# A wait for the landing of the group ahead, in the first round of gathers of a graph network

## The edit

A helper waits until the semaphore of group `g`'s slot has all the landings of that group, counted from the start of the first round. From the second group on, POOL calls it for the group ahead before it issues a group's gathers. The existing wait stays. The loops of the second and third rounds are untouched.

```diff
@@ -679,6 +679,9 @@
                 pool.wait_ge(read, count)
                 pool.memset(acc[:, :], 0.0).then_inc(s_zero, 1)
 
+            def rows_landed(g):
+                pool.wait_ge(r_land[g % NS], (g // NS + 1) * (16 * TPG))
+
             def gather_group(g, table, lists, ring):
                 for j in range(TPG):
                     pool.indirect_dma_start(ring[g % len(ring)][:, j * D:(j + 1) * D], None, table[:, :],
@@ -693,6 +696,8 @@
             for g in range(NG):
                 if g >= NEAR:
                     pool.wait_ge(s_msg[(g - NEAR) % 2], (g - NEAR) // 2 + 2)
+                if g:
+                    rows_landed(g - 1)
                 gather_group(g, xw_rows, srci, slots)
             zero_acc(n_st, NCH)
             pool.wait_ge(N1["stored"], NCH * CB + 3)
```

## What the kernel has to compute

```python
def _L0_gnn_ref(x, edge_index, edge_attr, W, edge_w, b):
    src, dst = (edge_index[0], edge_index[1])
    xw = x @ W                       # 6250 x 128
    ew = edge_attr @ edge_w          # 100000 x 128
    msg = xw[src] * ew
    out = jax.ops.segment_sum(msg, dst, num_segments=x.shape[0])
    return out + b
...
x = _layernorm(x + _L0_gnn_ref(x, edge_index, edge_attr_16, L0_gnn_W, L0_gnn_edge_w, L0_gnn_b), axis=-1)
x = _layernorm(x + _L1_gnn_ref(...), axis=-1)   # gathers ht[src, edge_types]
x = _layernorm(x + _L2_gnn_ref(...), axis=-1)   # gathers x[row], x[col]
x = _layernorm(x + _L3_gnn_ref(...), axis=-1)   # four layers of x[src]
```

## The kernel as it stood

| what | value |
|---|---|
| time of the profiled execution | 5279.44 us |
| its span | 5277.6 us |
| first gather of the first round starts | 82.1 us |
| last gather of the first round starts | 1100.8 us |
| first gather of the second round starts | 1250.5 us |
| PE, DVE, ACT, POOL busy, share of the span | 67%, 45%, 20%, 49% |
| granted TensorE clock, mean | 0.814 |

### Its profile

How to read it: one execution, slowest core, us unless ns; L and a number is a source line. 1 busy time by engine, 2 the same in 40 slices (tenths; PEclk the granted TensorE clock), 3 DMA queues, 4 the chain that set the end, 5 groups by cost and what they waited for, 6 DMA issues and landing times. The chain is left out here.

```text
span 5277.6 us, 67756 instructions
## 1 busy us (share of the span) xinstructions
PE 3517.0 (67%) x22480; PEld 2301.8 (44%) x22480; DVE 2356.4 (45%) x5073; ACT 1079.8 (20%) x2251; POOL 2572.6 (49%) x2510
## 2 busy tenths in 40 slices
PE   3877777877666666653333333357655999999997
PEld 3544444444444444442222222246652555555554
DVE  6555555544555555543444444448872131121303
ACT  1222222233111111122111111126651010010101
POOL 3777777724777777715777777743310000000001
PEclk8999999988888888865555555569986999999998
DMA  3333333334333333323444444446635767757574
GB/s 90 101 102 102 102 102 105 103 124 155 94 90 94 93 90 94 93 57 103 127 129 126 125 125 126 128 147 208 207 126 200 298 239 297 303 217 305 219 306 158
DMA packets 480910, 792.65 MB, mean 150 GB/s; under 512 B 108539, under 2 KB 281639, under 8 KB 480644
## 3 DMA queue, kind: packets, MB, share of 16 engines
q1 hardware_dynamic: 355888, 513.52, 27.8%
q0 software_dynamic: 90496, 189.62, 14.0%
q10 hardware_dynamic: 34260, 86.15, 4.2%
HBM read 597.40 MB, written 191.66 MB: 150 GB/s over the span
## 5 line engine op out<-in xcount | busy, mean ns | idle before, releaser
L1370 PE MATMUL psS<-big,xsb 128*128 128x448 f16 x2744 | 970.6, 354 | 30.5 <-DMA big<-A_rows 22.0
L1370 PE MATMUL psA<-big,xsb 128*128 128x448 f16 x2744 | 970.3, 354 | 0.0
L713 POOL DMA_INDIRECT big<-axt_rows,srci x784 | 821.6, 1048 | 265.9 <-issue 237.0
L684 POOL DMA_INDIRECT big<-xw_rows,srci x784 | 767.2, 979 | 322.9 <-issue 238.3
L684 POOL DMA_INDIRECT big<-ht_rows,reli x784 | 783.7, 1000 | 268.1 <-issue 232.5
L1142 PE MATMUL ps<-xsb 128*128 128x416 bf16 x3920 | 763.2, 352 | 0.0
L1116 PE MATMUL psS<-big 128*128 128x128 f32 x3136 | 519.6, 335 | 339.5 <-DMA big<-ht_rows,reli 336.5
L1116 PEld LDWEIGHTS psS<-big 128*128 128x128 f32 x3136 | 488.1, 245 | 415.6 <-DMA big<-ht_rows,reli 377.5
L823 ACT CAST xsb<-ps 128x416 f16<-128x416 f32 x784 | 396.0, 505 | 1202.5 <-PE ps L1142 1202.5
L1142 PEld LDWEIGHTS ps<-xsb 128*128 128x128 bf16 x3920 | 400.4, 102 | 309.1 <-issue 44.7
L1266 PE MATMUL ps<-identh,xsb 128*128 128x128 bf16 x784 | 101.4, 311 | 618.9 <-DVE xsb L1789 618.9
(11 more groups left out here) (254 smaller groups left out, 4182.2 us busy)
## 6 DMA issues: line engine op xcount, KB each, us to landing
big<-A_rows SPq DMA_DIRECT2D x112, 2744.0 KB, 15.6
A_rows<-xsb ACTq DMA_DIRECT2D x196, 416.0 KB, 2.6
xg_rows<-big SPq DMA_DIRECT2D x98, 512.0 KB, 4.0
big<-xg_rows SPq DMA_DIRECT2D x98, 512.0 KB, 3.4
ht_rows<-big SPq DMA_DIRECT2D x49, 512.0 KB, 2.6
big<-srcq_list SPq DMA_DIRECT2D x98, 256.0 KB, 4.2
big<-xw_rows,srci POOLq DMA_INDIRECT x784
big<-ht_rows,reli POOLq DMA_INDIRECT x784
```

What stands on the lines that cost most here:

```text
L684: pool.indirect_dma_start(ring[g % len(ring)][:, j * D:(j + 1) * D], None, table[:, :], bass.IndirectOffsetOnAxis(ap=lists[:, g * TPG + j: ...
L713: pool.indirect_dma_start(wide[g % NS][:, j, :], None, axt_rows[:, :], bass.IndirectOffsetOnAxis(ap=srci[:, g * TPG + j:g * TPG + j + 1], ...
L1370: m = pe.matmul(sums, xs[:, t, k, :], Aring[:, r, :, t, :], start=(t == 0), stop=(t == NB - 1))
```

## Measured

Change in run time: +4.7%.

The kernel with the change took 5522.05 us (median of 8 runs, 5517.55 to 5533.7), the kernel before 5273.38 us (median of 8). The ratio is 1.0474, with a 95% interval of 1.0462 to 1.0485: 249 us slower. The forecast was 5,418 us, slower, with a range up to 5,440 us.

What follows compares the result with a forecast made beforehand. POOL was taken to set the first round's pace, with nothing absorbing its waits: 96 groups at 1.5 us add 144 us to the kernel before (5,273 us), forecast as 5,418 us, range 5,395 to 5,440 us.

Steps and rivals of the forecast that it cites:

- What set the pace: First round, 82 to about 1,104 us: POOL sets the pace at 10.15 us a group; nothing absorbs the added wait.
- The landing: First round: a group's rows land within about 2.6 us of its last gather's start; 2.55 us was used.
- perhaps 0.2 us slower to wake: POOL's start after the landing wait: 0.2 us later than DVE's, making a group's last step 2.75 us, not 1.25.
- The step that was left out: First round, steps between a group's other gathers: no growth forecast; only the last step grows, by 1.5 us.
- 96 stops of 1.5 us: First round: waits ahead of the second and third group hide almost wholly; 96 groups remain, 144 us in all.
- The clock term: Dense closing stretch, granted clock already 0.98: it can return at most 2% of 1,195 us, 24 us.
- The rival: First round: queueing sets the gathers' pace; quicker gathers after draining repay the wait, about 5,270 us; chance within 0.2%: 0.03.

## Looking back

### Why the direction was right and the size was not

**What set the pace.** The forecast said that POOL sets the pace of the first round, that a wait for the landing puts the next group's first gather behind it, and that nothing absorbs this. That held. The round from first to last gather grew from 1,018.7 to 1,267.7 us, 249.0 us, and the kernel by 249 us (5273.4 to 5522.1). The main cause of the slowdown is that ahead of 95 groups POOL, which had no slack, stands still until the last of its rows has landed: the step from a group's last gather to the next group's first grew from 1.25 to 3.43 us, 207 of the 249 us (51 of them are a price of two waits at one gather, which comes below). With 96 such waits in place of 97, each for the group two earlier, which had long landed, the kernel took 5270.5 us beside 5269.0 (ratio 0.9999, 0.9987 to 1.0011); so it is the exposed time, not the presence of the wait.

**The landing.** I took 2.55 us from the last gather's start to the moment DVE goes on. It measured 2.69 us on average. The 0.14 us (13 us in all) come from 24 of 95 groups in which the rows landed after 2.9 to 3.35 us. In all 24 ACT had issued its store of 416 KB of count blocks between 0.7 us before and 0.5 us after the last gather's start; in none of the 71 others had it. In the trace before, no such store was issued within 1.5 us of a last gather's start, and no landing was late. The experiments agree: of 118 more landings that took over 2.9 us, 117 had such a store issued within 0.6 us of the last gather's start, and with the wait placed one gather later, where each store came 0.64 us or more after the last gather's start, none was late. No run moved the store alone, so this is a correlation. The rows of one such group in the changed kernel, with a landing 3.04 us after the last start:

```profile
323.02 0.34 ACTq L831 DMA_DIRECT2D A_rows<-xsb  x1
323.48 0.94 POOL L687 DMA_INDIRECT big<-xw_rows,srci  x1 [0.30 <-issue]
326.52 1.22 DVE L1684 TENSOR_TENSOR big<-big,ps 128x1024 f32<-128x1024 f32 x1 [7.73 <-DMA big<-xw_rows,srci]
```

**The step that failed first: POOL "perhaps 0.2 us slower to wake".** It started 0.74 us after DVE did on the same landing, 0.54 us more than I allowed, 51 us over 95 groups. I had read the 0.2 us from a gather that waited for one thing only: it started 0.27 us after DVE's product had ended (132.26 us), and PE's first work 0.05 us after it:

```profile
132.31 3.78 PE L1162 MATMUL ps<-xsb,attrT 128*128 128x512 f32 x4 [8.51 <-DVE big L1679]
```

In the changed kernel a group's first gather has two waits, and the one that is met last is the new one. With the older wait moved to another gather POOL started 0.24 us behind DVE after a stop just as long; with DVE raising the semaphore in place of the DMAs, and both waits still on one gather, it stayed at 0.69. So the two waits on one instruction cost about 0.5 us, neither the length of the stop nor the DMAs' semaphore. One early group shows that it matters which wait is met last: where the new wait had been met and the older one ended a stop of 12.8 us, the gather started 0.27 us behind the end of DVE's product, as before the change. The Trainium skill, "Perfetto Trace Analysis", section "Identifying Dependency Chains", says that an instruction that waits for several engines may have EventSemaphore instructions ahead of it with the further conditions. The trace agrees. The landing is waited for by such an instruction on POOL, and the older wait is on the gather itself. The two such records between 600 and 620 us:

```profile
L683 POOLq EVENT_SEMAPHORE  x2: 17/17/17, 605.4 to 617.9; - x2
```

They end with the landing, 0.02 us after DVE's product starts (605.37 and 617.89 us), and the gathers start 0.72 us later (606.10 and 618.62 us), as they do in all groups on average. In the early group the record stands at 123.3 us, ten microseconds before the gather was released, and cost nothing. In the kernels in which each gather has at most one wait the record is absent, and so is the half microsecond.

**The step that was left out: the steps between the other gathers.** I took the seven remaining steps of a group as unchanged. The second gather went from 0.94 to 1.39 us in most groups, and the step behind it grew by 0.41 us on average, 39 us in all. Behind its product DVE makes the next mask, a comparison of two operands from SBUF that takes 1.22 us. The trace before had the pattern: a gather that starts within that comparison ends no sooner than 0.8 us after the comparison's end. There the gather under it began 0.8 to 1.2 us into the comparison, so that it cost 0.08 us a group. The change shifted POOL against DVE, and the gather now begins 0.6 us into it. From the fourth group on, in this kernel, the one before and four of the experiments, 432 gathers that took longer than 0.97 us began within a comparison, and every one ended 0.80 to 0.83 us after the comparison did. For one that begins 0.15 us into it, as with the two waits taken apart, that makes 1.89 us instead of 0.94. With the comparison cut to one element in 128 (its masks stale) the second gather took 0.99 us, the round was 27 us shorter, and the kernel's ratio to the one before fell from 1.0474 to 1.0438. It did not fall by all of the 39 us because in ten groups the second gather, 1 us later than usual, was held for 1.96 us in another place.

A gather that had begun before the comparison, if only by 0.05 us, was not held (none took over 0.96 us), and DVE's product, with one operand in SBUF and one in PSUM, held none: the first gather runs beside it in 0.94 us. That fits the Trainium skill, "SBUF — State Buffer", section "Who interferes with whom": an instruction of VectorE with two SBUF inputs contends with one of GpSimd that reads SBUF, and one with a single SBUF input, outside the two-port modes, does not. The same section reports that `tensor_tensor` did not stall DMAs whose descriptors GpSimd makes, and infers that they need only the write side. For these gathers, which take their row numbers from SBUF, the measurement decides: they are held.

**The two terms hide each other.** With only the waits taken apart POOL started 0.50 us sooner in each group, but the kernel's ratio (1.0456, 1.0439 to 1.0474) cannot be told from the changed kernel's (1.0474): the second gather is held to the same moment, 0.81 us past the comparison. With the comparison cut as well the ratio was 1.0332, 56 us below the cut alone, of which 48 us (95 times 0.50) are the earlier start; the rest is the balance of smaller terms.

**The sum.** The forecast counted 96 stops of 1.5 us, 144 us; there were 95, 142.5 us. (With the 5,273 us of the kernel before, 144 us make 5,417, not the 5,418 given.) To these come 51 for the two waits, 39 for the held gather, 13 for the landing, 10 for a first-to-second step that is 1.01 us longer in every ninth group, less 7 for the fourth gather that is no longer held: 248.5 us, against 249 measured.

**The clock term.** The forecast allowed the dense closing stretch of PE at most 24 us of gain from a higher granted clock. It gave none: the granted clock was 0.98 there before and after, with the same work of PE.

**The rival.** That gathers would come quicker after a drained queue, and repay the wait, did not appear: from the third gather on they kept 1.25 us from start to start.

### What to carry to other kernels

Where one engine's issue rate sets the pace, a wait for the completion of its own last transfer costs the part of that transfer's latency that the usual step does not cover (here 2.69 us less 1.25), once for every wait; the same wait one group further back cost nothing here (ratio 0.9999). A change that shifts two engines against each other also moves which instructions overlap: look in the trace before for instructions whose duration varies, and ask which ones will lie under the long neighbour afterwards. And when an engine is to be released by the last of several conditions, look whether they sit on one instruction: here spreading them over two instructions saved 0.5 us each time, which became visible only when the next limit was lifted too.

### What the runs showed of the hardware

- From the fourth group on, a gather of 128 rows from a list in SBUF that starts inside a two-operand SBUF comparison of DVE ends 0.80 to 0.83 us after that comparison ends, whatever the phase, if it would have ended sooner alone. A held gather took up to 1.98 us in place of 0.94, and DVE's own duration did not change (1.22 us).
- A first gather with one wait starts 0.24 us behind DVE on the same landing, with two waits 0.73 us, if the landing is met last. With two waits the landing's is a separate instruction of POOL, and the gather starts 0.72 us after it ends. Scatter is under 0.02 us, but for one group in 95 with two waits (1.04 us) and the ten groups of the next item.
- In the changed kernel every ninth group (the 15th, 24th, 33rd and so on) has a gap of 1.32 us in place of 0.30 between its first two gathers. The kernel in which DVE passes the landing on and the one with the cut comparison show it in the same groups. The kernel with the wait one gather later has a first-to-second step about 1 us longer there, though no gather of its has two waits:

```profile
287.95 0.94 POOL L687 DMA_INDIRECT big<-xw_rows,srci  x1 [2.32 <-DMA big<-xw_rows,srci]
290.22 1.04 POOL L687 DMA_INDIRECT big<-xw_rows,srci  x1 [1.32 <-issue]
```

  It was absent before the change, with the wait for the group two earlier, and with the two waits taken apart. Its cause stays open.
- TensorE's granted clock fell in the longer round though PE had no more work in it: 0.94 before, 0.84 after. The same 4,114 matmuls took 894 us and not 775 of busy time (windows of the round before, then after: busy us of PE, PEld, DVE, ACT, POOL, then PEclk, DMA share, GB/s). POOL sets the pace here, and the sum of the gathers' steps leaves no time that this could have cost.

```profile
82.00:1104.00 1022.00, 774.66 (x4114) 474.12 (x4114) 550.09 (x1401) 221.97 (x486) 767.25 (x784) 0.94 0.34 100
```

```profile
82.00:1353.00 1271.00, 893.83 (x4114) 540.19 (x4114) 543.91 (x1400) 222.46 (x486) 799.13 (x784) 0.84 0.27 81
```
